# A four-layer graph kernel: nodes dealt to partitions in pairs, so that input and output rows move as 1 KB per partition

### What is the reference?

```python
h = relu(layernorm(x)); x = x + L0(h, h0, a, temp, adj)   # U = softmax(where(adj > 0, leaky_relu(f1 + f2.T), -big)); U @ h, then U @ feat
h = relu(layernorm(x)); x = x + L1(h, adj, adj, ...)      # A = tanh(adj*adj)*(adj > 0), top 350 of each row;  relu(A @ (tanh(h @ W_proj + b) @ W_gcn) + b)
h = relu(layernorm(x)); x = x + L2(h, x2, adj, adj, ...)  # ax = adj @ h and adj @ x2, each through three dense layers, then merged
h = relu(layernorm(x)); x = x + L3(h, input2, adj, ...)   # (softmax(where(adj > 0, ...)) * rowsum(adj) * 0.5 + adj * 0.5) @ input2
```

### Which lines change?

Node `256 s + 2 p + i` now sits on partition `p` of strip `s`, as its i-th row. Two consecutive nodes are one contiguous kilobyte in DRAM, so the loads of `y`, `x2`, `x`, `h0` and the store of `out` move one row of 1 KB per partition where they moved two of 512 B. A piece of `adj` now takes every second of 256 rows (row stride 32 KB instead of 16 KB in DRAM; still 128 rows of 2 KB), and a transposition reads every second column of a piece: the elements read are 8 bytes apart in a partition instead of 4. The kernel's own scratch arrays in DRAM (`feat_s`, `x1_s`, `xb_s`, `xc_s`, `ax_s`) keep their layout. Nothing is changed on VectorE, ScalarE or GpSimd.

```diff
--- before.py
+++ after.py
@@ -244,6 +244,10 @@
         rb_d = dram("rb_s", [128, 16, 512], F16)
         r3_d = dram("r3_s", [128, T, RW], F16)
         tile_rows = lambda t: t.rearrange("(t p) d -> p t d", p=128)
+        two_rows = lambda t: t.rearrange("(s p i) d -> p s (i d)", p=128, i=2)
+        flat = lambda q: q.rearrange("p i d -> p (i d)")
+        by_strip = lambda q: q.rearrange("p (s i) d -> p s (i d)", i=2)
+        adj_rows = adj.rearrange("(s p i) n -> s i p n", p=128, i=2)
         f1row = lambda k: f1_d[k].rearrange("t p -> (t p)")
         f1_piece = lambda k, s: f1row(k)[s * SW:(s + 1) * SW].partition_broadcast(128)
 
@@ -282,17 +286,17 @@
                 c = 2 * cp + cc
                 if s * 16 + q >= 8:
                     sp.wait_ge(sm("rows_used"), s * 16 + q - 7)
-                ld(piece(q), adj[s * SW + it * D:s * SW + (it + 1) * D, c * 512:(c + 1) * 512], f"rows_in{q % 8}")
+                ld(piece(q), adj_rows[s, it, :, c * 512:(c + 1) * 512], f"rows_in{q % 8}")
 
             def store_ax(s):
                 sp.wait_ge(sm("ax_ready"), 2 * s + 2)
                 ld(ax_d[:, s, :, :, :], EVx[:, s % 2, :].rearrange("p (i k d) -> p i k d", i=2, d=D), f"ax_stored{s % 2}")
 
-            ld(PY, tile_rows(y), "y_in")
-            ld(PX2, tile_rows(x2), "x2_in")
+            ld(by_strip(PY), two_rows(y), "y_in")
+            ld(by_strip(PX2), two_rows(x2), "x2_in")
             for q in range(4):
                 rows(0, q)
-            ld(PX, tile_rows(x), "x_in")
+            ld(by_strip(PX), two_rows(x), "x_in")
             for s in range(S):
                 for q in range(4 if s == 0 else 0, 16):
                     rows(s, q)
@@ -310,12 +314,12 @@
             store_ax(S - 2)
             load_ra(0)
             load_ra(1)
-            xt = tile_rows(x)
+            xt = two_rows(x)
 
             def load_h(s):
                 if s >= 2:
                     sp.wait_ge(sm("feat_ready"), s - 1)
-                ld(XIN[:, s % 2, :, :], xt[:, pair(s), :], f"xin{s % 2}")
+                ld(flat(XIN[:, s % 2, :, :]), xt[:, s, :], f"xin{s % 2}")
 
             def store_a(s):
                 sp.wait_ge(sm("feat_ready"), s + 1)
@@ -339,14 +343,14 @@
                     load_h(s + 2)
             sp.wait_ge(sm("feat_stored"), 16 * S)
 
-            h0t = tile_rows(h0)
+            h0t = two_rows(h0)
 
             def load_b(s):
                 if s > 0:
                     sp.wait_ge(sm("xin_free_b"), s)
-                ld(XIN[:, 0, :, :], xt[:, pair(s), :], "xin_b")
+                ld(flat(XIN[:, 0, :, :]), xt[:, s, :], "xin_b")
                 ld(XIN[:, 1, :, :], feat_d[:, pair(s), :], "xin_b")
-                ld(XIN[:, 2, :, :], h0t[:, pair(s), :], "xin_b")
+                ld(flat(XIN[:, 2, :, :]), h0t[:, s, :], "xin_b")
 
             load_b(0)
             for k, v in enumerate((b_gcn, bm, a1.rearrange("d o -> (d o)"))):
@@ -424,7 +428,7 @@
                 ld(XIN[:, 0, :, :], xc_d[:, pair(s), :], "xin_3")
                 ld(XIN[:, 1, :, :], ax_d[:, s, :, 0, :], "xin_3")
 
-            ot = tile_rows(out)
+            ot = two_rows(out)
             load_3(0)
             load_f1(2)
             load_f1(3)
@@ -434,7 +438,7 @@
                 if s + 1 < S:
                     load_3(s + 1)
                 sp.wait_ge(sm("out_ready"), s + 1)
-                ld(ot[:, pair(s), :], ST32[:], "out_stored")
+                ld(ot[:, s, :], flat(ST32), "out_stored")
             sp.wait_ge(sm("out_stored"), 16 * S)
 
             def general():
@@ -1532,10 +1536,10 @@
                 for cc in range(2):
                     q = cp * 4 + it * 2 + cc
                     pe.wait_ge(sm(f"rows_in{q % 8}"), s * 32 + 16 * (q // 8 + 1))
-                    rows = piece(q).bitcast(BF16).rearrange("p (c two) -> p c two", two=2)
+                    rows = piece(q).bitcast(BF16).rearrange("p (k c i two) -> p k i c two", k=2, i=2, two=2)
                     for b in range(4):
                         o = (cc * 4 + b) * D
-                        ins = pe.transpose(ps[r % 2][:].bitcast(BF16)[:, o:o + D], rows[:, b * D:(b + 1) * D, 1], IDB[:])
+                        ins = pe.transpose(ps[r % 2][:].bitcast(BF16)[:, o:o + D], rows[:, b // 2, b % 2, :, 1], IDB[:])
                     ins.then_inc(sm("rows_used"), 1)
 
             def f1_transposed():
```

### What did one profiled run look like?

How to read it: one execution, slowest core, us unless ns; L and a number is a source line. 1 busy time by engine, 2 the same in 40 slices (tenths; PEclk the granted TensorE clock), 3 DMA queues, 4 the chain that set the end, 5 groups by cost and what they waited for, 6 DMA issues and landing times. The chain is left out here.

```text
span 1395.7 us, 26820 instructions
## 1 busy us (share of the span) xinstructions
PE 1302.2 (93%) x10793; PEld 1041.0 (75%) x10793; DVE 929.5 (67%) x2982; ACT 501.2 (36%) x834; POOL 71.6 (5%) x92
## 2 busy tenths in 40 slices
PE   1899899999999999999999999998799999999996
PEld 0455455555888888888888888886677778788885
DVE  3789978896666665544544435444877787978784
ACT  2745345552223232377677652113233331000000
POOL 0200001000000000000100101100000000000000
PEclk9999999999999999999999999999999999999998
DMA  9768789874101000311111131120011000211110
GB/s 261 246 210 269 259 307 332 271 259 138 35 31 50 24 24 17 101 32 31 47 31 32 46 105 39 39 101 23 24 35 35 28 24 16 61 32 46 31 43 17
DMA packets 96624, 130.94 MB, mean 94 GB/s; under 512 B 10448, under 2 KB 55280, under 8 KB 95472
## 3 DMA queue, kind: packets, MB, share of 16 engines
q1 hardware_dynamic: 92480, 120.24, 26.5%
q0 software_dynamic: 1856, 8.60, 1.8%
q10 hardware_dynamic: 2160, 0.34, 0.2%
HBM read 105.85 MB, written 23.30 MB: 93 GB/s over the span
## 5 line engine op out<-in xcount | busy, mean ns | idle before, releaser
L1580 PE MATMUL ps<-RR,GH 128*128 128x264 f16 (+1 forms) x3072 | 689.0, 275 | 5.0 <-DVE GH L1005 2.7
L1580 PE MATMUL ps<-RR,AT 128*128 128x264 f16 (+1 forms) x3072 | 688.9, 275 | 0.0
L1580 PEld LDWEIGHTS ps<-RR,GH 128*128 128x128 fp8e4 x3072 | 301.0, 98 | 48.8 <-issue 4.3
L1580 PEld LDWEIGHTS ps<-RR,AT 128*128 128x128 fp8e4 x3072 | 300.9, 98 | 43.8
L1562 PE MATMUL ps<-RR,AT 128*128 128x512 f16 x1024 | 245.8, 385 | 6.1 <-DVE EV L616 6.1
L1655 PE MATMUL ps<-RR,AT 128*128 128x256 f16 x2048 | 241.4, 274 | 0.4 <-DVE BUF L868 0.4
L1655 PEld LDWEIGHTS ps<-RR,AT 128*128 128x128 fp8e4 x2048 | 201.7, 99 | 31.8 <-issue 0.7
L1342 ACT ACTIVATE AT<-ps 128x1024 uint8<-128x1024 bf16 x128 | 130.5, 1024 | 151.0 <-PE ps L1538 151.0
L650 DVE TENSOR_SCALAR STG<-F1R,F2N 128x256 uint8<-128x256 f32 x640 | 174.8, 348 | 0.0
L1562 PEld LDWEIGHTS ps<-RR,AT 128*128 128x128 fp8e4 x1024 | 96.3, 99 | 102.0 <-DVE EV L616 6.4
L1395 ACT ACTIVATE EV<-ps 128x264 f32<-128x264 f32 x128 | 42.6, 384 | 282.4 <-PE ps L1580 250.2
(11 more groups left out here) (217 smaller groups left out, 1087.5 us busy)
## 6 DMA issues: line engine op xcount, KB each, us to landing
STG<-in_adj_dram SPq DMA_DIRECT2D x128, 256.0 KB, 3.9
BUF<-in_adj_dram SPq DMA_DIRECT2D x128, 256.0 KB, 3.8
r_s<-AT POOLq DMA_DIRECT2D x8, 528.0 KB, 6.1
RR<-r_s SPq DMA_DIRECT2D x2, 2112.0 KB, 8.2
ax_s<-EV SPq DMA_DIRECT2D x16, 256.0 KB, 4.1
BUF<-in_x_dram SPq DMA_DIRECT2D x32, 128.0 KB, 2.3
ra_s<-AT POOLq DMA_DIRECT2D x1, 2112.0 KB, 8.2
RR<-ra_s SPq DMA_DIRECT2D x2, 1056.0 KB, 5.1
```

The lines of the kernel that those rows point to most:

```text
L1580: ins = pe.matmul(ps[banks[it][g]][:, 0:width], left(s, jb, it) if g else GHf[:, s % 2, o:o + D], right[jb // 16][:, jb % 16, g * width:(g ...
```

### What were the times without the change?

| | before |
|---|---|
| median of 3 runs | 1396.11 us |
| profiled execution: time / span | 1397.46 / 1395.7 us |
| TensorE matmul busy | 1302.2 us, 93% of the span |
| TensorE weight load busy (overlaps) | 1041.0 us, 75% |
| VectorE / ScalarE busy | 929.5 us, 67% / 501.2 us, 36% |
| DMA packets under 512 B / under 2 KB / under 8 KB / all | 10448 / 55280 / 95472 / 96624 |
| bytes moved by DMA | 130.94 MB |

### What did the forecast say?

The DMA was taken to bound the start and TensorE the rest. Three opening loads at 1.1 us less each shift the opening by 2 to 3 us, with nothing for the wider read: 1396 - 3 = 1393 us, between 1386 and 1401.

### Faster or slower?

The changed kernel takes 1392.49 us (median; 1389.11 to 1395.31), the kernel before 1396.31 us in the same comparison (1394.6 to 1401.22). The profiled execution has a span of 1392.2 us, 3.5 us less than before.

What follows compares the result with a forecast made beforehand.

Steps and rivals of the forecast that it cites:

- The sum: Opening: three whole loads, 1.1 us less each, shift everything TensorE-bound forward by 2 to 3 us; 1396 - 3 = 1393 us.
- The premise behind the estimate: Opening loads: old ones move in packets of 512 B at 30.5 ns, from x2 ending 7.79 us after y.
- The estimate of 52.6 ns for 1 KB: Opening loads: straight line between 30.5 ns (512 B) and 97 ns (2 KB of adj), so 6.7 us for 2 MB.
- Transfers of the later passes: Later passes: shorter loads mostly hidden behind TensorE; store of out counts only in its last instance, a few tenths.
- The wider read: Weight loads of the transpositions: 98 ns at 4 bytes, as for contiguous fp8, so 8 bytes probably costs nothing.
- The strongest way to the other side: Transpositions: weight loads 49 ns longer, unhidden, 1024 of them add 50 us, about 1443 us; chance of slower 0.16.

### Why was the prediction right?

**The main cause.** The kernel before spends its first 24 us waiting for `y` and `x2`, and the rows of `adj` behind them. Loaded in rows of 1 KB these arrays land sooner, the first product starts at 42.97 us instead of 46.96, and the rest of the program, which TensorE paces, follows. With only these three loads put back to 512 B rows the first product started at 46.98 us and the kernel took 1395.55 us, 0.9992 of the time before; with only the later passes put back it took 0.9964, and the changed kernel 0.997. With the three loads in rows of 2 KB the first product started at 40.84 us and the kernel took 0.9946 of the time before: the gain follows the length of the contiguous row.

**The sum.** The prediction counted 1.1 us for each of the three loads and 2 to 3 us in all; 4.0 us were measured at the first product. The second and third load gave 1.14 and 1.16 us, as reckoned. The term that was mis-sized is the first: `y` gave 1.74 us, and by another way than its rate. Its bytes started to move sooner: from 3 to 5 us the DMA engines were 95% busy instead of 15%, while from 5 to 10 us they moved no more than before (261 against 285 GB/s). The prediction had no term for the time before the first byte. The predicted 1393 us still lies 0.5 us from the measured 1392.49 us: a saving of 3 us was forecast and 3.8 us were measured.

**The premise behind the estimate was wrong.** It took the old loads for packets of 512 B at 30.5 ns, a figure got by dividing 7.79 us, and not read. The records show packets of 2 KB, each gathered from four rows, at 113 ns. The estimate of 52.6 ns for 1 KB still came out close to the recorded 50 ns, because the time per byte that went into it was about right (113 / 4 = 28 ns for 512 B against the assumed 30.5 ns). That a straight line from a packet that these loads do not contain comes so close is in part luck. The packets by size in a stretch would have shown it beforehand: 1079 packets moved 2.18 MB between 5 and 14 us.

**Transfers of the later passes.** They were counted as mostly hidden, and are: with them put back to 512 B the kernel took 1393.44 us, 0.9964 of the time before, which cannot be told from the changed kernel's 0.997. The stretch that the prediction read for it, 150 to 300 us, lies in the opening; the later passes bear it out by themselves, with TensorE busy for 279.70 of the 280 us from 440 to 720 us in the kernel before.

**The wider read.** The prediction held that a spacing of 8 bytes probably costs nothing, because 4 bytes cost no more than a contiguous load. The load did rise, from 98 to 113 ns; the time did not, since a round of eight transpositions and eight matmuls still takes 2.17 to 2.18 us. The strongest way to the other side was priced at 49 ns times 1024, 50 us, from a dense run at 122 ns per transposition. That price was far too high. With the read 16 bytes apart a load took 147 ns, just these 49 ns more than at 4, and the kernel took 1394.83 us, about 2.4 us more than with the read at 8 and at the edge of the noise. Even the dense run hid it: 16 transpositions in a row took 1.95, 1.96 and 1.99 us with reads 4, 8 and 16 bytes apart. In the interleaved rounds a transposition adds only about 56 ns (eight in 0.45 us, 315.56 to 316.01 us), less than the 113 ns of its own weight load, so consecutive loads overlap in the records and the recorded length of one is not what it occupies. The Trainium skill ("SBUF — State Buffer", section "Door 1: The DMA port swizzle") says that SBUF is read in lines of 16 bytes and that at least two accesses in a line keep full bandwidth. The trace agrees in part: four, two and one access in a line took 98, 113 and 147 ns, so the step from four to two is already visible, though the largest step is the one to a single access.

**What the clock did.** In the two profiled executions the lead of 4.0 us at the first product was 5.0 us at the start of pass a and 3.5 us at the end. The granted clock was at its lower level (1.2 GHz) for a shorter time near 145 us, and an idle time there was 0.4 us shorter; at the start of pass 1 the clock fell once more, which took about 1.7 us by estimate. These stretches differ from one execution to the next: the profiled execution with the three loads put back started its first product 4 us later than the changed kernel and still had a span of 1389.5 us against 1392.2. So the 3.5 us between two spans are no proof of the gain; the medians and the start of the first product are.

### What carries over to other kernels?

Look first at what the program waits for before its first matmul: there the time saved on a load counts in full (4.0 us at the first product, 3.8 us in the median), while in the later passes, where TensorE is busy nearly all the time (279.70 of the 280 us from 440 to 720 us), shorter transfers gained nothing that could be measured. Choose the order of rows over partitions so that the first loads are long contiguous rows (here 2 KB took a DMA engine 113, 99 and 87 ns as four, two and one row), and weigh the wider on-chip read by the period of the loop, not by the length of the instruction that reads. Read packet sizes from the DMA records of the stretch; the shape in the program did not tell them.

### What was not expected of the hardware?

- Four rows of 512 B, far apart in DRAM and adjacent in SBUF, were recorded as one packet of 2 KB at 113 ns, 30% longer than a contiguous 2 KB (87 ns). In the later passes, where two rows lie side by side, they were recorded as packets of 512 B.
- The first load of the program began to move about 2 us later in the old form (DMA 15% busy from 3 to 5 us; 14% with the old loads put back, 95% and 78% with rows of 1 and 2 KB). The issue instruction of the second load behind it took 8.96 us, against 3.02 us after and 0.57 us with rows of 2 KB. Why the start is late was not measured apart.
- A weight load of 128 x 128 bf16 took 98, 113 and 147 ns with its elements 4, 8 and 16 bytes apart. The first 15 ns did not show in the time of a round (2.17 to 2.18 us in both kernels), and of the other 34 ns about 6 ns per transposition did (2.22 to 2.23 us).
